# Linear attention regrouped, and the next image's projections moved into the weighing of values, in a three-layer vision block

**Profile.** One profiled execution on the slowest core, in us unless ns is written; L12 is line 12 of the kernel. 1 busy time (PEld: TensorE's weight loads), 2 busy tenths in 40 slices (PEclk: granted clock), 3 DMA queues, 4 the chain that ended last, 5 costly groups with the idle time before them and its releaser, 6 DMA issues.

```text
span 605.9 us, 8930 instructions
## 1 busy us (share of the span) xinstructions
PE 467.6 (77%) x2785; PEld 396.4 (65%) x2785; DVE 343.8 (57%) x1013; ACT 179.2 (30%) x376; POOL 218.4 (36%) x219
## 2 busy tenths in 40 slices
PE   5789899989987889967794120598888888878847
PEld 3358678876776757766583120488777777777747
DVE  4815975489625796355542288555545545545526
ACT  2051325132260322601230120133333333333333
POOL 0001000101701107111073162457777777777610
PEclk9559899989997999979697555599999999999969
DMA  6000000200002000013102210011111111111177
GB/s 221 1 1 1 0 0 1 71 2 0 2 0 70 2 0 2 1 36 131 54 1 11 79 39 2 27 38 52 53 54 54 53 49 53 53 51 49 44 199 232
DMA packets 23396, 27.06 MB, mean 45 GB/s; under 512 B 5574, under 2 KB 18630, under 8 KB 23208
## 3 DMA queue, kind: packets, MB, share of 16 engines
q1 hardware_dynamic: 17176, 16.98, 9.6%
q0 software_dynamic: 6176, 9.51, 5.2%
HBM read 17.54 MB, written 9.07 MB: 44 GB/s over the span
## 4 chain that ended last, share of the span: by engine, by line
PE 29%; POOL 19%; DVE 18%; issue 17%; DMA 13%; ACT 3%; POOLq 0%; SPq 0%; DVEq 0%; ACTq 0%
PE bank_c L350 13%; DMA ids_dram<-tok_sb,slots_sb 8%; POOL ids_dram L1210 7%; PE bank_s L350 7%; PE bank_a L350 7%; POOL probs_sb L1242 6%; POOL y_dram L1246 4%; DMA probs_sb<-ln_dram,tok_slot_sb 4%; DVE row_max_sb L805 3%; DVE ln_sb L838 3%; DVE weights_sb L866 2%; DVE tie_sb L920 1%; PE bank_c L584 1%; POOL rstd_sb L1205 1%; ACT probs_sb L671 1%
## 5 line engine op out<-in xcount | busy, mean ns | idle before, releaser
L1153 DVE TENSOR_TENSOR probs_sb<-probs_sb,bank_s 128x341 f32<-128x341 f32 x72 | 36.8, 511 | 83.3 <-ACT probs_sb L739 83.3
L1246 POOL DMA_INDIRECT y_dram<-probs_sb,id_slot_sb x72 | 71.5, 993 | 31.1 <-issue 20.3
L1242 POOL DMA_INDIRECT probs_sb<-ln_dram,tok_slot_sb x72 | 69.3, 962 | 32.5 <-issue 18.3
L350 PE MATMUL bank_s<-weights_sb,x_hi_sb 128*128 x288 | 76.0, 347 | 3.8 <-DVE x_lo_sb L1148 1.9
L350 PE MATMUL bank_c<-v_ext_sb,probs_sb 128*128 128x129 f32 x512 | 66.4, 292 | 15.4 <-DVE t_sb L880 10.4
L350 PEld LDWEIGHTS bank_c<-v_ext_sb,probs_sb 128*128 128x128 f32 x512 | 64.0, 206 | 18.3 <-DVE t_sb L880 10.7
L1205 POOL TENSOR_TENSOR rstd_sb<-var_eps_sb,minus_half_sb 128x4 f32<-128x4 f32 x16 | 16.3, 1016 | 164.9 <-DVE var_eps_sb L832 164.6
L1210 POOL DMA_INDIRECT ids_dram<-tok_sb,slots_sb x48 | 47.4, 987 | 71.5 <-DVE slots_sb L965 38.5
L693 ACT CAST weights_sb<-bank_s 128x1024 fp32r<-128x1024 f32 x32 | 32.4, 1013 | 89.4 <-PE bank_s L350 89.4
L838 DVE TENSOR_SCALAR ln_sb<-t_sb,mean_var_sb,rstd_sb 128x128 f32<-128x128 f32 x64 | 23.5, 430 | 52.5 <-POOL rstd_sb L1205 52.3
L805 DVE TENSOR_REDUCE row_max_sb<-bank_a 128x1 f32<-128x512 f32 x64 | 41.2, 686 | 18.3 <-PE bank_a L350 18.2
(11 more groups left out here) (181 smaller groups left out, 914.1 us busy)
## 6 DMA issues: line engine op xcount, KB each, us to landing
probs_sb<-y_dram SPq DMA_DIRECT2D x16, 256.0 KB, 5.3
probs_sb<-in_w_dram SPq DMA_DIRECT2D x1, 2728.0 KB, 9.0
xc_sb<-in_x_dram SPq DMA_DIRECT2D x4, 512.0 KB, 4.3
ln_dram<-ln_sb SPq DMA_DIRECT2D x4, 512.0 KB, 3.6
probs_sb<-ln_dram,tok_slot_sb POOLq DMA_INDIRECT x72, 2.5
y_dram<-probs_sb,id_slot_sb POOLq DMA_INDIRECT x72, 2.3
out_dram<-ln_sb SPq DMA_DIRECT2D x4, 256.0 KB, 3.8
ids_dram<-tok_sb,slots_sb POOLq DMA_INDIRECT x48
```

Of the source, the lines that this page charges most:

```text
L350: return nc.tensor.matmul(bank, lhsT, rhs, start=start, stop=stop)
L1153: V.tensor_tensor(hidden[k % 2][:, 0:HID], silu1[k % 2], bank_s[k % 2][:, H13 + HID:H13 + HID2], ALU.mult).then_inc(hidden_ready, 1)
L1242: G.indirect_dma_start(x_rows[k], None, ln2_dram, bass.IndirectOffsetOnAxis(ap=tok_slot[:, k:k + 1], axis=0)).then_inc(gathered[k], 16)
L1246: G.indirect_dma_start(y_dram, bass.IndirectOffsetOnAxis(ap=id_slot[:, k:k + 1], axis=0), y_rows[k], None).then_inc(scattered[k], 16)
```

**Timings so far.**

| | before |
|---|---|
| median of 3 runs | 606.91 us (606.84 to 609.26) |
| profiled execution, its own time | 607.7 us |
| its span | 605.9 us |
| TensorE busy | 467.6 us (77%) |
| VectorE busy | 343.8 us (57%) |
| ScalarE busy | 179.2 us (30%) |
| GpSimd busy | 218.4 us (36%) |
| shares of the chain that ended last | PE 29%, POOL 19%, DVE 18%, issue 17%, DMA 13% |

**Reference program.**

```python
q, k, v = 1x1 convolutions of x                     # 16, 16 and 128 channels
x = gamma * softmax(q k^T / 4) v + x                # 1024 x 1024 per image
t = tokens(x)                                       # (image, 1024, 128)
h = (ln(t) @ qkv_w + qkv_b).transpose(0, 2, 1).reshape(Bsz, 2, Hh, D, Nseq)
attn = einsum('bhdn,dr->bhrd', h[:, 0], lunchbox) * scale
res = einsum('bhrd,bhdn->bhnd', attn, h[:, 1])      # 8 heads
t = t + res.reshape(Bsz, Nseq, Hh * D) @ proj_w + proj_b
t = t + top2_of_8_experts(ln(t))                    # silu(x w1) * (x w3) w2, 341 wide
```

**Change tried.** The value weights are no longer scaled per image and multiplied into effective weights. Instead each round makes one head's values from the tokens (`head_values`, with weights turned and split once at the start), the head's factor is applied when the values are copied out, and `project_heads` multiplies them with the projection, transposed; the result gets its bias on VectorE (`keep_outT`) and is turned back (`turn_out`). The query/key, token and value projections of the next image, its stacks and its first score tile move into the weighing loop, score tiles 1 and 2 to just behind it, the other row maxima into later rounds; `set_slots` moves from behind round 1 to behind round 3. `v_ext` and `xt` get a second buffer. The separate increments behind some waits (`wait_apart`) go.

```diff
-            def head_weight(i, hd):
-                pe.wait_ge(norm_step, i * NORM_STEPS + G_STEP[hd // 4])
                 s = S[hd % 2]
-                    for n, (g, w) in enumerate(((g_wv_hi, wp_hi), (g_wv_hi, wp_lo), (g_wv_lo, wp_hi))):
-                        last = mm(bank_s[hd % 2][:, h * HALF:(h + 1) * HALF], g[:, hd, :],
-                                  w[:, 4 * h:4 * h + 4, :].rearrange("p k c -> p (k c)"), start=(n == 0), stop=(n == 2))
+            def head_values(i, hd):
+                for n, (w, t) in enumerate(((wv_hi, lnT_hi), (wv_lo, lnT_hi), (wv_hi, lnT_lo))):
+                    for h in range(2):
+                        last = mm(bank_s[hd % 2][:, h * HALF:(h + 1) * HALF], w[:, hd * C:(hd + 1) * C], t[:, h * HALF:(h + 1) * HALF],
+                                  start=(n == 0), stop=(n == 2))
...
-            def linear_attention(i, h, k):
-                    last = mm(bank_c[h][:, :], t[:, k:N:HEADS], w[:, k, 4 * h:4 * h + 4, :].rearrange("p h c -> p (h c)"),
+            def project_heads(i, pair, ks):
+                dst = bank_c[h][:, r * 2 * P:(r + 1) * 2 * P]
+                for k in ks:
+                    for n, (w, v) in enumerate(((wp_hi, vh_hi), (wp_lo, vh_hi), (wp_hi, vh_lo))):
+                        last = mm(dst, w[:, k, :], v[:, 2 * r:2 * r + 2, k * P:(k + 1) * P],
...
                 for n in range(TILES):
                     weigh_values(i, n)
+                    if not first and n == 0:
+                        turn_out(i - 1, 1)
+                    if not last and n == 1:
+                        project_qk(i + 1)
                     if not first and n == 3: ...
                     if not first and n == 4: ...
+                    if not last and n == 5:
+                        project_xt(i + 1)
+                    if not last and n == 6:
+                        project_v(i + 1)
+                    if not last and n == 7:
+                        scores_by_query(i + 1, 0)
+                turn_ln1(i, 0)
                 if not last:
-                    project_qk(i + 1)
-                    project_xt(i + 1)
-                turn_ln1(i, 0)
+                    scores_by_query(i + 1, 1)
                 if not first:
                     rank(i - 1)
+                if not last:
+                    scores_by_query(i + 1, 2)
                 turn_ln1(i, 1)
+                head_values(i, 0)
                 head_sums(i)
-                if not last:
-                    project_v(i + 1)
+                head_values(i, 1)
+                for hd in range(2, HEADS):
...
# VectorE, rounds of the heads
-                for hd in range(HEADS):
-                    low_weff(i, hd)
-                    if hd == 0:
-                        low_lnT(i)
-                    if hd == 1 and not first:
+                low_head_values(i, 0)
+                low_head_values(i, 1)
+                for hd in range(2, HEADS):
+                    if hd == 3:
+                        keep_bias(i)
+                    low_head_values(i, hd)
+                    if hd == 3 and not first:
                         set_slots(i - 1)
-                add_bias(i)
-                linear_attended(i)
+                keep_outT(i, 0)
+                linear_attended(i, 0)
+                norm2(i, 0)
                 if not first and not last:
                     set_gates(i - 1)
+                keep_outT(i, 1)
```

More of the change, by code:

```diff
@@ L72, in conv_attn_moe_kernel @@
     VCOLS = C + 1
+    RING = 4
+    PAIRS = HEADS // 2
     ids_dram = nc.dram_tensor("ids_dram", [SLOTS, 1], I32, kind="Internal").ap()
@@ L104, in conv_attn_moe_kernel @@
         routerT_s = sb("routerT_s", [P, EXPERTS])
-        weights = sb("weights", [P, 2 * HEADS * HEADS * C])
-        weff_hi, weff_lo = (weights[:, k * HEADS * HEADS * C:(k + 1) * HEADS * HEADS * C].bitcast(F32R)
-                            .rearrange("p (k h c) -> p k h c", h=HEADS, c=C) for k in range(2))
+        weights = sb("weights", [P, 2 * EXPERTS * HID2])
+        vh_hi, vh_lo = (weights[:, k * RING * N:(k + 1) * RING * N].bitcast(F32R)
+                        .rearrange("p (h n) -> p h n", n=N) for k in range(2))
         W13 = EXPERTS * HID2
@@ L228, in routed, with order_a, scores @@
[L228 to L232, removed]
+        def order_a(h):
+            def scores(i, tiles):
+                return [("scores", i, n) for n in tiles]
+            order = [("qk", 0, 0), ("xt", 0, 0), ("v", 0, 0)] + scores(0, range(TILES)) + [("rows", 0, 0)]
+            for i in range(IMAGES + 1):
+                order += [("turned", i - 1, 0)] * (i > 0) + [("qk", i + 1, 0)] * (i + 1 < IMAGES)
+                order += [("ln2", i - 1, 0)] * (i > 0) + [("route", i - 1, 0)] * (i > 0 and h == 0)
+                if i + 1 < IMAGES:
+                    order += [("xt", i + 1, 0), ("v", i + 1, 0)] + scores(i + 1, range(TILES)) + [("rows", i + 1, 0)]
+            return order
@@ new lines, in order_s, with order_c @@
+        def order_s(b):
+            order = [("scores", 0, m) for m in range(K)]
+            for i in range(IMAGES + 1):
+                order += [("rank", i - 1, 0)] * (i > 0 and b == 0)
+                if i < IMAGES:
+                    order += [("vh", i, k) for k in range(HEADS // 2)]
+                if i + 1 < IMAGES:
+                    order += [("scores", i + 1, m) for m in range(K)]
+            return order
+        def order_c(b):
+            return [use for i in range(IMAGES) for use in [("pv", i, k) for k in range(K)]
+                    + [("ln1", i, 0), ("qsum" if b == 0 else "bias", i, 0), ("attn", i, 0)]]
@@ L234, in conv_attn_moe_kernel @@
+        A = [Uses(sem(f"a_filled{h}"), sem(f"a_drained{h}"), order_a(h)) for h in range(2)]
+        S = [Uses(sem(f"s_filled{b}"), sem(f"s_drained{b}"), order_s(b)) for b in range(2)]
+        Cb = [Uses(sem(f"c_filled{b}"), sem(f"c_drained{b}"), order_c(b)) for b in range(2)]
         stack_step, max_step = sem("stack_step"), sem("max_step")
@@ L427, in turn_ln1, with turn_wv @@
                 turn_half(bank_c[h], ln1, h).then_inc(Cb[h].filled, 1)
+            def turn_wv():
+                pe.wait_ge(loaded["attn"], 16 * 7)
+                for h in range(2):
+                    for j in range(4):
+                        last = nc.tensor.transpose(bank_c[h][:, j * C:(j + 1) * C], wvD_s[:, 4 * h + j, :], ident)
+                    last.then_inc(wv_turned, 1)
+                nc.tensor.transpose(bank_s[0][:, 0:P], bpB_s[:], ident).then_inc(wv_turned, 1)
             def head_sums(i):
@@ L446, in head_weight @@
                 last.then_inc(s.filled, 1)
             def biases(i):
[L449 to L453, removed]
-            def linear_attention(i, h, k):
-                if k == 0:
-                    pe.wait_ge(lnT_split, 2 * i + 2)
-                    for s in S:
-                        pe.wait_ge(s.drained, s.after(i, "weff", 2 * h + 1))
-                for n, (t, w) in enumerate(((lnT_hi, weff_hi), (lnT_hi, weff_lo), (lnT_lo, weff_hi))):
-                    last = mm(bank_c[h][:, :], t[:, k:N:HEADS], w[:, k, 4 * h:4 * h + 4, :].rearrange("p h c -> p (h c)"),
-                              start=False, stop=(k == HEADS - 1 and n == 2))
-                if k == HEADS - 1:
-                    last.then_inc(Cb[h].filled, 1)
+                pe.wait_ge(g_step, i * G_STEPS + G_STEPS)
@@ new lines, in biases @@
+                pe.wait_ge(Cb[1].drained, Cb[1].before(i, "bias"))
+                mm(bank_c[1][:, 0:HEADS], wp_sum[:], g_bv[:]).then_inc(Cb[1].filled, 1)
+            def project_heads(i, pair, ks):
+                h, r = pair // 2, pair % 2
+                if ks.start == 0:
+                    for s in S:
+                        pe.wait_ge(s.drained, s.after(i, "vh", pair))
+                    if r == 0:
+                        pe.wait_ge(Cb[h].drained, Cb[h].before(i, "attn"))
+                dst = bank_c[h][:, r * 2 * P:(r + 1) * 2 * P]
+                for k in ks:
+                    for n, (w, v) in enumerate(((wp_hi, vh_hi), (wp_lo, vh_hi), (wp_hi, vh_lo))):
+                        last = mm(dst, w[:, k, :], v[:, 2 * r:2 * r + 2, k * P:(k + 1) * P],
+                                  start=(k == 0 and n == 0), stop=(k == HEADS - 1 and n == 2))
+                if r == 1 and ks.stop == HEADS:
+                    last.then_inc(Cb[h].filled, 1)
@@ L466, in turn_ln2, with turn_out @@
+            def turn_out(i, h):
+                pe.wait_ge(Cb[h].drained, Cb[h].after(i, "attn"))
+                pe.wait_ge(A[h].drained, A[h].before(i, "turned"))
+                for j in range(4):
+                    n = 4 * h + j
+                    last = nc.tensor.transpose(bank_a[h][:, j * C:(j + 1) * C], outT[:, n * P:(n + 1) * P], ident)
+                last.then_inc(A[h].filled, 1)
             def turn_ln2(i, h):
                 pe.wait_ge(norm_step, i * NORM_STEPS + LN2_STEP[h])
-                pe.wait_ge(A[h].drained, A[h].before(*routed(A[h], i, "ln2")))
```

(115 more changed lines are left out.)

147 lines of the change are left out of this document (64 added, 83 removed).

**After the run.** Run time went up by 9.6%.

The changed kernel took 666.15 us (median of 10 runs, 662.73 to 669.28) against 608.33 us for the kernel before in the same comparison: a ratio of 1.0959, 95% interval 1.0929 to 1.099. Its profiled execution took 667.93 us with a span of 666.1 us; the kernel before had 605.9 us.

What follows compares the result with a forecast made beforehand. Images 1 to 3 were taken as bound by a loop through GpSimd, not TensorE. First slots 11 us later, full image plus 7, last image minus 4, last turn plus 1: 607 + 15 = 622 us, range 605 to 635.

Steps and rivals of the forecast that it cites:

- the wait for the moved projection's input: Query/key projection moved into the weighing: priced at its duration, 1.9 us; the prediction names no wait for its input.
- what the moved work adds in front of the first slots and in the full image: Up to the first slots and in the full image: about 11 us, then about 8 us (7 in the sum).
- credits: Between weighing and rounds: about 5 us saved by value-weight scaling, splitting and projections gone; some of image 0's weighing returns in rounds.
- The sum: Whole kernel: first slots 11 us later, full image plus 7, last image minus 4, last turn plus 1: 607 + 15 = 622 us.
- the loop through GpSimd: Images 1 to 3: period is 35.3 us of scatters, left alone, plus 42.3 us from deviations to slots, which lengthens.
- the slots coming two rounds later: Rounds before the slots are written: a copy of 1.0 us and subtraction of 1.2 us per round, about 5 us more.
- The first slots: Start of the loop: about 11 us later, as the weighing of images 0 and 1 grows and some comes back in rounds.
- The full image behind them: From deviations to slots in the full image: grows by about 8 us in the text, 7 us in the sum.
- the 3.8 us for the value projection: In the weighing: duration read from the profile before for the value projection moved there, counted ahead of the tokens' normalisation.
- The last image: Last image, without projections or maxima: gives back 4 us.
- The strongest way to the other side: Rounds shrink more than counted, slots come no later even behind round 3: 601 us; chance of faster by over 0.5%: 0.15.

**Why the prediction was wrong.**

It said slower, and why the kernel is slower was half seen: 622 us and at most 635 us were forecast, 666.15 us were measured. Two steps failed: the wait for the moved projection's input was put at nothing, and what the moved work adds in front of the first slots and in the full image was taken at half its size, with credits for the rounds that did not come.

**The main cause.** The loss comes from where the work was put, not from the new association. With the association alone, everything else in its old place, the kernel took 620.34 us against 619.14 for the kernel before on that chip (ratio 1.0022, interval 0.9989 to 1.0056), where the whole change has 1.0959. Of the 9.6%, 3.9% are the late input, 2.8% the slots written two rounds later, and about 1.7% the projections inside the weighing; about 1% is left for the early score tiles and row maxima and isn't resolved. These steps come from runs on different chips, each as a ratio to the kernel before; the last two are rough, since their intervals are up to 1.5% wide.

**The step that was missed: when the moved work's input arrives.** The sum priced the query/key projection in the weighing at its own duration and never asked whether its image had been loaded. SyncE issues that load behind the store of the last normalised tokens, and in the changed kernel TensorE stood 8.0 us for it in image 1 and 7.1 us in image 2, then ran the projection at half clock (3.78 us instead of 1.88). The profile before had the warning: the load was issued at 113.8 us and landed at 119.2, 11.5 us behind the first product of that image's weighing, and the projection used it at 124.8 us, so there were 5.6 us of slack. Behind two weighing tiles of 1.95 us the projection is ready about 4 us after the first product; by estimate from these rows it had to wait about 7.5 us. With the load issued ahead of the store the ratio fell from 1.0959 to 1.0571, 24 us.

**Right: the loop through GpSimd.** The prediction said that scatters of ids, their landing and the second deviations set the period of images 1 to 3, and that the slots coming two rounds later would lengthen it. With the load issued ahead of the store, and then the slots alone moved back by two rounds, the ratio fell from 1.0571 to 1.0294, 17 us in three images, 5.7 us each; the prediction had taken 5 us. In the traces the stretch from deviations to slots was 7.4 us shorter in image 2 and 6.0 us in image 3.

**The mis-sized terms.** The first slots were to come 11 us later; they came 36.8 us later in the profiled execution. With the load ahead of the store it was 21.4 us, still twice the estimate; half of that, 10.6 us, had come up by the end of image 0 (the next weighing started at 118.3 us instead of 107.7). The full image behind them was to grow by about 8 us in the prediction's text and by 7 in its sum; it grew by 23.0, and by 13.4 us with the load ahead of the store, again nearly twice. One term was even taken too large: the 3.8 us for the value projection were read in a stretch at half clock (granted 0.50), and in its new place it took 1.95 us at full clock. Part of the excess can be seen: TensorE waits for the values (`v_ext_sb`, 4.9 us in three waits), for row maxima (12.1 us in nine) and for the columns of maxima (9.3 us in three), chains over VectorE that the sum left out. Not all of these waits lie on the chain that ended last, and how the excess divides over them isn't shown. The last image was to give back 4 us; it lost 2.3 us. It has no projections and no maxima, but the slots are two rounds late there too: with only the slots moved back it took 40.1 us from deviations to slots, 3.5 us less than the 43.6 of the kernel before.

**The credits.** The prediction set about 5 us against the loss, for projections gone from between weighing and rounds, and expected some of the longer weighing of image 0 to come back in its rounds. Neither was seen: from the first product of image 1's weighing to its scatters the changed kernel took 62.3 us (122.37 to 184.70) against 40.2 (107.74 to 147.94). The wait for the load has 8.0 us of these 22.1. And image 0, from where VectorE has taken up its last weighing tile to the start of the next weighing, took 60.1 us (62.3 to 122.4) instead of 50.7 (57.1 to 107.7), behind a weighing that itself ended 5.2 us later. Work moved to an earlier part of the same chain shortened nothing.

**The clock goes with the loss, and its share is open.** TensorE's granted clock fell from 0.882 to 0.810 over the span and was near half (0.54) at 66 to 84 us and 156 to 178 us. With the load ahead of the store, products that nobody reads were put into TensorE's gaps: the clock rose from 0.77 to 1.00 from 62 to 84 us, but the time went only from a ratio of 1.0571 to 1.0506, intervals that overlap. Those products cost time themselves, and behind them the clock fell again, so this bounds nothing tightly. The other side shows in image 0, which has the same products in the same order with the load ahead of the store, whether the slots are late or early: in one trace the clock was 0.83 from 62 to 106 us and the next weighing started at 118.3 us, in the other, from the other chip, 0.72 and 121.1 us. So some 3 us in one image can go with the clock; no run parts it from the waits it comes with. The Trainium skill, page "TensorE: Matmul & The Clock Gate", section "HAM oscillation — how this bites in real kernels", tells of kernels whose waits for DMAs throttle TensorE; the trace agrees as to the direction, with a projection at half clock behind 8.0 us of waiting for a load. The clock was also low where TensorE waited for no load (0.54 from 66 to 84 us).

**The range.** Its upper end, 635 us, left 13 us above a sum of the terms thought of, and no room for one that was not: a wait that stands in no row of the trace of before, since the order of the work had hidden it, and that has to be worked out from when the input landed. The strongest way to the other side that the prediction named, rounds that shrink so far that the time falls to 601 us, did not happen.

**What to carry to other kernels.**

Before an operation is moved earlier, look up when each of its inputs was ready in the trace of before, and what the queue that brings it waits for; the slack between the load's landing and its use is the most that a move gets for free, here 5.6 us. Find the loop that sets the period, here slots, scatters, deviations, slots, and judge every move by whether it lengthens a link of it: small operations of VectorE set two rounds later cost 17 us, while a whole regrouping of the products beside the loop cost nothing that could be measured. When a large change mixes a new computation with a new order of work, time them apart first.

**What the runs showed of the hardware.**

A copy out of PSUM that writes with a stride took 1.7 times as long. These are groups of the kernel after, all by ScalarE out of PSUM, 512 columns each (columns: busy us, mean ns, idle before):

```profile
L740 ACT CAST lnT_hi_sb<-bank_c 128x512 fp32r<-128x512 f32 x8 | 8.1, 1017 | 25.1 <-PE bank_c L444 25.1
...
L743 ACT ACTIVATE lnT_sb<-bank_c 128x512 f32<-128x512 f32 x8 | 4.9, 610 | 2.4 <-DVE lnT_lo_sb L919 2.4
...
L701 ACT ACTIVATE qk_hi_sb<-bank_a,vec_s_sb 128x512 fp32r<-128x512 f32 x6 | 4.1, 688 | 41.3 <-PE bank_a L373 41.3
L702 ACT ACTIVATE qk_sum_sb<-bank_a,vec_s_sb 128x512 f32<-128x512 f32 x6 | 4.1, 684 | 0.0
```

The first writes every 128th element in turn, the second runs of neighbours: 1017 against 610 ns. The output types of these two differ too, but the last two rows set the type aside: one operation with a bias, written to neighbours as fp32r and as f32, took 688 and 684 ns. What is left between the first two is the stride and the form of the operation: a plain copy, the slower one, against one that also sums its row. The Trainium skill, page "SBUF — State Buffer", section "Door 1: The DMA port swizzle (why `[64,N]` ≈ `[32,N]`)", says that accesses which cross to a new 16-byte line each time pay a penalty; the rows agree in direction.

TensorE's clock fell to half without any long stop: from 61.7 to 71.2 us of the changed kernel its waits were each below 2 us (1.59, 0.33, 0.86 and 1.20 us), and the granted clock was 0.54 from 66 to 84 us. It varied from one execution to the next: with the same products in the same order it was 0.78 there with the load ahead of the store and 0.58 with the slots early as well. With the gaps filled it was 1.00.
